# Scan input in a PSUM bank, one scan per state, and the pair sums dealt out anew over VectorE, GpSimd and TensorE

## The chip, the cores and the metric

The kernel runs on one core of a Trainium2 chip. The metric is the device time of one execution in microseconds; lower is better.

## The reference, cut to what matters

The whole is a two-block model over a batch of 128 sequences of 32 tokens of width 256, with a context of 257 tokens each. The change lies in the first half of the kernel, which computes, in one pass over the batch, a cross-attention, the projections and the selective scan of block 0, and beside them the keys and key-value sums that the linear attention of block 1 will need from the context:

```python
attn = softmax(einsum(c @ wq, layernorm(x) @ wk)); x = x + attn @ V          # L0_xattn
gate = sigmoid(x @ W_gate.T + b_gate)                                        # L0_attn, x after layernorm
x_proj, delta_proj = split(x @ W_in.T + b_in); delta = relu(delta_proj)
h_t = h_(t-1) * exp(A * delta_t) + (x_t * delta_t) * B_mat                   # 16 states for each of 512 channels
y_t = h_t @ C[0] + x_t * D_vec;  out = (gate * y) @ W_out.T + b_out
k = relu(ctx @ Wk + bk) / scale; k = k**3 * |k| / |k**3|                     # L1_xattn
kv = einsum('bhjc,bhjd->bhcd', k, ctx @ Wv); ksum = k.sum(axis=2)
```

## The kernel before, in words

Everything is written out by hand: five instruction streams (SyncE for the loads, TensorE, ScalarE, VectorE, GpSimd) that meet only at semaphores. The first loop has 37 steps (G = 0 to 36). A step works on up to four things at once, and the function `stages` names them:

- A = G, a group of 4 sequences (128 tokens): attention scores (`pe_scores`), softmax, values, and the keys of its 4 sequences b = 0 to 3 (`pe_keys`, drained by `dve_keys` into `kcube`, squared on ScalarE by `act_square`, cubed on GpSimd by `pool_cube`, scaled by `act_normalise`). A exists in steps 0 to 31.
- C = G - 1, the group before: what is left of its keys and their products with the context (`pe_gram`), the products with the value weights (`pe_finish`), the key sums (`pe_key_sums`, then `pe_sums`, which turns them), which VectorE adds to `kv_all` and `ks_all`.
- J = G - 4, one scan block: 128 channels by 512 tokens (16 sequences). There are 32 of them, so J exists in steps 4 to 35. TensorE projects `delta`, `x` and `gate` (`pe_project`, all three through one bank `ps_p`). Then there are 8 pairs q = 0 to 7 of states; ScalarE writes a pair's decays exp(A delta) into `abuf[q % 2]` (`act_decay`), VectorE runs the recurrence (`dve_scan`), and the pairs are summed to y.
- Z = J - 1: the last pairs of the block before, which are scanned at the start of the step, and its result `yg`.

In the kernel before, one `TENSOR_TENSOR_SCAN` runs over 1024 elements, both states of a pair. Its second input is the product u = x * delta in SBUF: for the pairs in `BY_POOL` (1, 2, 3, 5, 7) first scaled by ScalarE with the state's weight into `gP`, summed later by GpSimd (`pool_add`); for the pairs in `BY_PE` (0, 4, 6) the unscaled `u2`, whose two halves are equal, so that VectorE has to copy it once; TensorE sums these with diagonal weights (`pe_states`). Each stream is in order: whatever stands behind a waiting instruction waits too.

Every fourth step (g = 0) also has the output projection of 4 finished blocks (`pe_out` on TensorE, `dve_out` on VectorE), and every fourth (g = 3) the queries of the next four groups (`pe_queries`, `act_query`).

A second loop follows (from about 1500 us on), which the change leaves as it is.

Of the kernel before, what the change touches and what calls it, by code (L numbers as in the profile page):

```python
# [15 lines left out]
P = 128  # L16
# [15 lines left out]
BY_POOL = (1, 2, 3, 5, 7)  # L32
BY_PE = tuple(q for q in range(NPAIR) if q not in BY_POOL)
# [90 lines left out]
def loop1(nc, a, outer, alloc, g):  # L124
# [11 lines left out]
    with stack:  # L136
# [48 lines left out]
        delta = sb("delta", [P, TS])  # L185
        u2 = sb("u2", [P, 2, TS])
        dx = sb("dx", [P, TS])
        gate = sb("gate", [P, TS])
        abuf = [sb(f"abuf{i}", [P, 2, TS]) for i in range(2)]
        gL = [sb(f"gL{i}", [P, 2, TS]) for i in range(2)]  # L190
        gP = [sb(f"gP{i}", [P, 2, TS]) for i in range(2)]
# [9 lines left out]
            "pj_full pj_act pj_dve delta_ready dx_ready u_ready u2_ready gate_ready decay_ready uw_ready scan_done y_full pacc_done "  # L201
# [190 lines left out]
def main1(nc, a, v):  # L392
    (ident, ones, nhalf, roots, kv_all, ks_all, cx, cT, m_qk, wv, w_k, wv1, w_pT, w_oT, kbias, ones_b, epi, bout, a_neg, w_st, d_vec,
     b_x, b_dl, b_gh, db_x, left_n, shifted, pairmask, diag, kcube, ksq, junk, s26, rat, rk, Gs, kvt, kse, xcur, xT, qT, bst, mv0, mv1,
     ve0, ve1, rstd0, rstd1, nbias, mx, negm, rsum, rinv, pr, plm, pT, o_sb, oT, lnh, xb, hT, delta, u2, dx, gate, abuf, gL, gP, yac, yg) = (
# [3 lines left out]
            "ve0 ve1 rstd0 rstd1 nbias mx negm rsum rinv pr plm pT o_sb oT lnh xb hT delta u2 dx gate abuf gL gP yac yg").split())  # L399
# [155 lines left out]
    def pe_states(pe, J, q):  # L555
# [3 lines left out]
        pe.wait_ge(S["scan_done"], NPAIR * J + q + 1)  # L559
        if k == 0 and J:  # L560
            pe.wait_ge(S["y_read"], J)
        for i in range(2):
            last = pe.matmul(ps_y[:, :], diag[:, J % CB, 2 * k + i, :], gL[k % 2][:, i, :], start=(k == 0 and i == 0),  # L563
                             stop=(k == NPE - 1 and i == 1))
# [24 lines left out]
    def pe_step(pe, G):  # L589
# [3 lines left out]
        if A is not None:  # L593
            pe_scores(pe, A)
        if J is not None:
            pe_project(pe, "delta", J)
        if A is not None:
            pe_keys(pe, A, 0)
# [3 lines left out]
        if Z is not None:  # L602
            pe_states(pe, Z, 6)
# [3 lines left out]
        if A is not None:  # L607
# [34 lines left out]
        if J is not None:  # L642
            pe_states(pe, J, 0)
# [8 lines left out]
        if A is not None:  # L652
            pe_gram(pe, A, 0)
        if C is not None:
            pe_sums(pe, C)
# [9 lines left out]
        if A is not None:  # L665
            pe.wait_ge(S["lnh_ready"], A + 1)
            for dc in range(DC):
                last = pe.transpose(ps_m[:, dc * P:(dc + 1) * P], lnh[:, dc * P:(dc + 1) * P], ident[:, :])
            last.then_inc(S["hT_full"], 1)
        if J is not None:  # L670
            pe_states(pe, J, 4)
# [1219 lines left out]
```

## Time and profile before

| | us |
|---|---|
| median of three runs (lowest, highest) | 2345.69 (2336.03, 2345.74) |
| the profiled execution, its own time | 2347.52 |
| its span in the trace | 2345.7 |
| VectorE busy in the span | 1783.0 |
| ScalarE busy | 1478.5 |
| GpSimd busy | 1419.3 |
| TensorE busy (matmul) | 1900.3 |

The span runs from the first to the last recorded instruction. The profiled execution's own time is 1.8 us longer. Busy times are sums over the span; a TensorE that is busy is not one at its peak.

### The profile page before, as it was taken

What the parts mean: (1) busy time and instruction counts of PE and PEld (TensorE: products, weight loads), DVE (VectorE), ACT (ScalarE), POOL (GpSimd) and SP (SyncE); (2) the same over time, 40 slices, a digit from 0 to 9 for tenths busy, and PEclk for the clock granted to TensorE, in tenths of its full rate; (3) what the DMA queues carried; (4) which work ended last, traced back from release to release, by engine and by line L of the source; (5) the groups of instructions that cost most, each with busy time, mean ns of one, the idle gap of its engine ahead of it and who ended that gap; (6) DMA issues with size and microseconds to landing.
All of it is one profiled execution on the core that took longest, in us unless ns stands there. A gap on an engine that the chain in (4) does not pass through costs nothing. (4 is left out here: it accounts for less than half of the span.)

```text
span 2345.7 us, 41366 instructions
## 1 busy us (share of the span) xinstructions
PE 1900.3 (81%) x14355; PEld 1251.0 (53%) x14355; DVE 1783.0 (76%) x2721; ACT 1478.5 (63%) x3431; POOL 1419.3 (61%) x1300
## 2 busy tenths in 40 slices
PE   4897898898898888898898864357888888989874
PEld 2554455555554554555555531246666666767653
DVE  3348888887887888888878889545788888888863
ACT  2457776776776777767767766213566566666554
POOL 1436766666666666666666666325767767777651
PEclk8999999999999999999999987678889989899975
DMA  7221122111111111121121110100000000000000
GB/s 189 96 86 57 41 66 66 46 65 64 57 52 64 57 54 62 57 75 41 57 66 46 33 61 0 51 10 8 10 11 11 13 12 11 11 13 11 9 8 10
DMA packets 48369, 103.19 MB, mean 44 GB/s; under 512 B 6384, under 2 KB 25072, under 8 KB 43376
## 3 DMA queue, kind: packets, MB, share of 16 engines
q1 hardware_dynamic: 48240, 101.57, 13.8%
q8 instruction: 69, 1.13, 0.2%
q14 instruction: 60, 0.49, 0.1%
HBM read 93.03 MB, written 8.52 MB: 43 GB/s over the span
## 5 line engine op out<-in xcount | busy, mean ns | idle before, releaser
L847 POOL TENSOR_TENSOR kcube<-kcube,ksq 128x512 f32<-128x512 f32 x128 | 242.1, 1891 | 405.8 <-ACT ksq L711 405.8
L857 POOL TENSOR_TENSOR yac<-yac,gP 128x1024 f32<-128x1024 f32 x128 | 365.2, 2853 | 74.2 <-DVE gP L928 72.5
L928 DVE TENSOR_TENSOR_SCAN gP<-abuf,gP 128x1024 f32<-128x1024 f32 x128 | 369.8, 2889 | 11.3 <-ACT gP L697 10.3
L682 ACT ACTIVATE abuf<-delta,cols 128x496 f32<-128x496 f32 x512 | 332.1, 698 | 28.9 <-DVE gP L928 19.3
L522 PE MATMUL ps_kv<-kcube,cx 128*128 128x256 f32 x1024 | 248.3, 386 | 61.9 <-ACT kcube L729 41.8
L697 ACT ACTIVATE gP<-u,cols 128x512 f32<-128x512 f32 x320 | 211.9, 711 | 75.8 <-POOL yac L857 75.8
L510 PE MATMUL ps_kv<-w_k,cT 128*128 128x256 f32 x1024 | 255.3, 392 | 0.0
L522 PEld LDWEIGHTS ps_kv<-kcube,cx 128*128 128x128 f32 x1024 | 191.3, 191 | 118.6 <-ACT kcube L729 53.4
L928 DVE TENSOR_TENSOR_SCAN gL<-abuf,u 128x1024 f32<-128x1024 f32 x96 | 239.5, 2495 | 11.6 <-ACT abuf L682 10.9
L563 PE MATMUL ps_t<-gL,diag 128*128 128x512 f32 x384 | 209.5, 673 | 42.5 <-DVE gL L928 35.7
L576 PE MATMUL ps_kv<-hT,w_pT 128*128 128x512 f32 x384 | 191.9, 624 | 25.8 <-ACT delta L758 23.1
L510 PEld LDWEIGHTS ps_kv<-w_k,cT 128*128 128x128 f32 x1024 | 184.0, 189 | 48.8 <-issue 29.0
L938 DVE TENSOR_TENSOR kcube<-ps_kv,epi 128x512 f32<-128x512 f32 x128 | 87.5, 684 | 130.7 <-PE ps_kv L510 130.7
L718 ACT ACTIVATE junk<-kcube 128x256 bf16<-128x256 f32 x256 | 103.6, 406 | 84.5 <-POOL kcube L847 84.4
L563 PEld LDWEIGHTS ps_t<-gL,diag 128*128 128x128 f32 x384 | 76.5, 213 | 127.3 <-issue 77.3
L729 ACT ACTIVATE kcube<-kcube,rk 128x256 f32<-128x256 f32 x256 | 108.7, 495 | 43.4 <-POOL rk L841 43.4
L837 POOL TENSOR_TENSOR rat<-s,roots 128x8 f32<-128x8 f32 x64 | 105.9, 1655 | 32.9 <-ACT junk L718 32.9
L576 PEld LDWEIGHTS ps_kv<-hT,w_pT 128*128 128x128 f32 x384 | 70.9, 194 | 101.7 <-issue 63.6
L737 ACT ACTIVATE Gs<-ps_kv 128x512 f32<-128x512 f32 x128 | 74.9, 585 | 74.6 <-PE ps_kv L522 74.2
L1447 PE MATMUL ps_t<-pjT,gT 128*128 128x256 f32 x512 | 117.7, 384 | 0.0
L1576 POOL TENSOR_TENSOR kTm<-kTe,mask 128x1024 f32<-128x1024 f32 x32 | 92.4, 2888 | 36.9 <-ACT kTe L1486 36.9
L1050 DVE SCALAR_TENSOR_TENSOR nbias<-mv,rstd 128x1 f32<-128x1 f32 x32 | 65.0, 2030 | 60.5 <-POOL rstd L880 60.5
(312 smaller groups left out, 4439.4 us busy)
## 6 DMA issues: line engine op xcount, KB each, us to landing
cT<-in_h_ctxT SPq DMA_DIRECT2D x32, 1028.0 KB, 4.9
cx<-in_ctx SPq DMA_DIRECT2D x32, 1024.0 KB, 5.5
xT<-in_h_xT SPq DMA_DIRECT2D x8, 512.0 KB, 3.8
xcur<-in_x SPq DMA_DIRECT2D x32, 128.0 KB, 2.0
x_mid<-xb SPq DMA_DIRECT2D x16, 256.0 KB, 2.2
x_c<-x_mid SPq DMA_DIRECT2D x32, 128.0 KB, 2.0
out<-y SPq DMA_DIRECT2D x32, 128.0 KB, 1.7
kv_all<-vleft SPq DMA_DIRECT2D x8, 256.0 KB, 11.1
```

Source lines behind the costliest of these rows:

```text
L510: last = pe.matmul(bank[:, j * D:(j + 1) * D], cT[G % 2][:, b, dc, j * P:(j + 1) * P], w_k[:, dc, :], start=False, stop=(dc == DC - 1), sk ...
L522: last = pe.matmul(ps_g[:, dc * D:(dc + 1) * D], cx[G % 2][:, b, j, dc * P:(dc + 1) * P], kcube[N % RING][:, j, :], start=(j == 0), stop=( ...
L563: last = pe.matmul(ps_y[:, :], diag[:, J % CB, 2 * k + i, :], gL[k % 2][:, i, :], start=(k == 0 and i == 0), stop=(k == NPE - 1 and i == 1))
L576: last = pe.matmul(ps_p, w_pT[:, dc, r * P:(r + 1) * P], hT[s % 2][:, dc, :], start=(dc == 0), stop=(dc == DC - 1))
L682: last = act.activation(abuf[q % 2][:, i, :].rearrange("p (b t) -> p b t", t=T)[:, :, 1:T], delta[:, :].rearrange("p (b t) -> p b t", t=T) ...
L697: last = act.activation(gP[k % 2][:, i, :], u2[:, 0, :], ACT.Copy, scale=w_st[:, J % CB, 2 * q + i:2 * q + i + 1])
L729: last = act.activation(t[:, j, :], t[:, j, :], ACT.Copy, scale=rk[k % 2][:, 2 * i + j:2 * i + j + 1])
L837: pool.tensor_tensor(rat[p][:, :], s26[p][:, :], roots[:, :], ALU.pow).then_inc(S["rat_ready"], 1)
L847: pool.tensor_tensor(t[:, :, :], t[:, :, :], ksq[:, :, :], ALU.mult).then_inc(S["k3_ready"], 1)
L857: pool.tensor_tensor(yac[:, :, :], yac[:, :, :], gP[k % 2][:, :, :], ALU.add).then_inc(S["pacc_done"], 1)
L928: dve.tensor_tensor_scan(dst[:, :, :].rearrange("p i n -> p (i n)"), aa, src[:, :, :].rearrange("p i n -> p (i n)"), 0.0, ALU.mult, ALU.ad ...
L1447: last = pe.matmul(ps_c1[:, 0:D], gT[:, f, :], W["pjT"][:, f, :], start=(f == 0), stop=(f == FC - 1))
```

## The change

- **u in PSUM.** The product u is written by VectorE into a PSUM bank of its own (`ps_u`, the bank that held the attention scores), and all sixteen scans of a block read it there, unscaled. The copy of u is gone. The scores move into the bank of the key sums (`ps_c2`, `ps_s = ps_f`), so they and the key sums now wait for each other.
- **One scan per state.** `dve_scan` issues two scans of 512 elements with a semaphore step each; ScalarE's decays signal by halves too.
- **Weights afterwards.** For the pairs that GpSimd sums, ScalarE scales the scanned states in place (`act_weigh`, two passes a pair, after the scan) and no longer u before it.
- **The pairs dealt out anew.** Pair 0 is summed by VectorE (two `SCALAR_TENSOR_TENSOR` into `dx`, which GpSimd then adds), pairs 1 to 6 by GpSimd (`yac` and three `gP` buffers), pair 7 by TensorE.
- **Order.** Several pieces stand elsewhere in their streams, and `delta` has two buffers.

```diff
-BY_POOL = (1, 2, 3, 5, 7)
-BY_PE = tuple(q for q in range(NPAIR) if q not in BY_POOL)
+BY_POOL = (1, 2, 3, 4, 5, 6)
+BY_PE = tuple(q for q in range(1, NPAIR) if q not in BY_POOL)
...
-    ps_s, ps_m, ps_f, ps_y = v["ps_s"], v["ps_m"], v["ps_c2"], v["ps_t"]
+    ps_u, ps_m, ps_f, ps_y = v["ps_s"], v["ps_m"], v["ps_c2"], v["ps_t"]
+    ps_s = ps_f
...
 def pe_scores(pe, G):
+        if G >= 2:
+            pe.wait_ge(S["ks_added"], G - 1)
...
 def pe_key_sums(pe, G):
+        if G + 1 < NG:
+            pe.wait_ge(S["p_ready"], G + 2)
...
+    def pool_home(q):
+        k = BY_POOL.index(q)
+        return yac if k == 0 else gP[(k - 1) % 3]
 def act_decay(act, J, q):
-        if q >= 2 or J:
-            act.wait_ge(S["scan_done"], NPAIR * J + q - 1)
...
+            if q >= 2 or J:
+                act.wait_ge(S["scan_done"], NST * J + 2 * q + i - 3)
...
+    def act_weigh(act, J, q):
+
+        t = pool_home(q)
+        for i in range(2):
+            act.wait_ge(S["scan_done"], NST * J + 2 * q + i + 1)
+            last = act.activation(t[:, i, :], t[:, i, :], ACT.Copy, scale=w_st[:, J % CB, 2 * q + i:2 * q + i + 1])
+        last.then_inc(S["scaled"], 1)
...
 def pool_add(pool, J, q):
-        pool.wait_ge(S["scan_done"], NPAIR * J + q + 1)
         k = BY_POOL.index(q)
+        pool.wait_ge(S["scaled"], NADD * J + k + 1)
...
 def dve_scan(dve, J, q):
+            elif k >= 4:
+                dve.wait_ge(S["pacc_done"], NADD * J + k - 2)
...
-        dve.tensor_tensor_scan(dst[:, :, :].rearrange("p i n -> p (i n)"), aa, src[:, :, :].rearrange("p i n -> p (i n)"), 0.0,
-                               ALU.mult, ALU.add).then_inc(S["scan_done"], 1)
+        for i in range(2):
+            dve.wait_ge(S["decay_ready"], NST * J + 2 * q + i + 1)
+            dve.tensor_tensor_scan(dst[:, i, :], abuf[q % 2][:, i, :], ps_u[:, :], 0.0, ALU.mult, ALU.add).then_inc(S["scan_done"], 1)
...
-            dve.wait_ge(S["pj_dve"], dve_took("x", J))
-            dve.tensor_copy(u2[:, 1, :], u2[:, 0, :]).then_inc(S["u2_ready"], 1)
...
+        if J is not None:
+            dve.wait_ge(S["pj_act"], act_took("x", J))
+            for i in range(2):
+                dve.wait_ge(S["scan_done"], NST * J + i + 1)
+                if i:
+                    dve.wait_ge(S["dx_summed"], 2 * J + 1)
+                dve.scalar_tensor_tensor(out=dx[:, :], in0=g0[:, i, :], scalar=w_st[:, J % CB, i:i + 1], in1=dx[:, :],
+                                         op0=ALU.mult, op1=ALU.add).then_inc(S["dx_summed"], 1)
```

TensorE's stream at the start of an ordinary step, before (`ps_s` scores, `ps_kv` keys, projections or context products, `ps_t` the sum of states, `ps_m` transposes):

```order
L498 MATMUL ps_s<-cT,qT 32x257 x8
L576 MATMUL ps_kv<-hT,w_pT 128x512 x2
L507 MATMUL ps_kv<-kbias,ones_b 128x512
L510 MATMUL ps_kv<-w_k,cT 128x256 x4
L576 MATMUL ps_kv<-hT,w_pT 128x512 x2
L563 MATMUL ps_t<-gL,diag 128x512 x2
L522 MATMUL ps_kv<-kcube,cx 128x256 x4
L613 MATMUL ps_m<-ident,pr 128x128 x2
```

And in the changed kernel, from the turned key sums that close the step before:

```order
L557 MATMUL ps_c<-ident,kse 128x128 x2
L501 MATMUL ps_c<-cT,qT 32x257 x8
L510 MATMUL ps_kv<-kbias,ones_b 128x512
L513 MATMUL ps_kv<-w_k,cT 128x256 x4
L604 MATMUL ps_m<-ident,lnh 128x128 x2
L525 MATMUL ps_kv<-kcube,cx 128x256 x4
L581 MATMUL ps_kv<-hT,w_pT 128x512 x4
L525 MATMUL ps_kv<-kcube,cx 128x256 x4
L621 MATMUL ps_m<-ident,pr 128x128 x2
```

The projection of `delta` stood second and now stands behind the keys, the transposes of `lnh` and a context product; `delta` and `x` follow each other with nothing between (x4). The scores now write `ps_c`.

VectorE's stream at the end of an ordinary step, before (`kcube` the keys' drain, `kv_all` and `ks_all` the sums of group C):

```order
L928 SCALAR_TENSOR_TENSOR gL<-abuf,u 128x1024
L1050 SCALAR_TENSOR_TENSOR nbias<-mv,rstd 128x1
L938 TENSOR_TENSOR kcube<-ps_kv,epi 128x512
L1057 SCALAR_TENSOR_TENSOR kv_all<-kvt,pairmask,kv_all 128x128
L1062 TENSOR_TENSOR ks_all<-ks_all,ps_c 128x8
L1064 SCALAR_TENSOR_TENSOR kv_all<-kvt,pairmask,kv_all 128x128
L928 SCALAR_TENSOR_TENSOR gP<-abuf,gP 128x1024
L900 BN_STATS bst<-xcur 128x6
```

And in the changed kernel (the scans are the rows of line 942; `ps_s` is here the name of the bank that holds u):

```order
L942 SCALAR_TENSOR_TENSOR gP<-abuf,ps_s 128x512 x2
L951 TENSOR_TENSOR kcube<-ps_kv,epi 128x512
L1070 SCALAR_TENSOR_TENSOR kv_all<-kvt,pairmask,kv_all 128x128
L1079 SCALAR_TENSOR_TENSOR nbias<-mv,rstd 128x1
L942 SCALAR_TENSOR_TENSOR gP<-abuf,ps_s 128x512 x2
L1089 TENSOR_TENSOR ks_all<-ks_all,ps_c 128x8
L1091 SCALAR_TENSOR_TENSOR kv_all<-kvt,pairmask,kv_all 128x128
L910 BN_STATS bst<-xcur 128x6
```

The addition to `ks_all`, which lets the next scores go, stood ahead of the scans of pair 5 and now stands behind them.

GpSimd's stream from the start of a step, before and then in the changed kernel (`yac<-yac,gP` adds a pair, `kcube` cubes the keys of one sequence):

```order
L841 TENSOR_TENSOR rk<-rat 128x4
L857 TENSOR_TENSOR yac<-yac,gP 128x1024 x2
L847 TENSOR_TENSOR kcube<-kcube,ksq 128x512 x2
L837 TENSOR_TENSOR rat<-s_0,roots 128x8
L841 TENSOR_TENSOR rk<-rat 128x4
```

```order
L849 TENSOR_TENSOR rk<-rat 128x4
L865 TENSOR_TENSOR yac<-yac,gP 128x1024
L855 TENSOR_TENSOR kcube<-kcube,ksq 128x512
L865 TENSOR_TENSOR yac<-yac,gP 128x1024 x2
L855 TENSOR_TENSOR kcube<-kcube,ksq 128x512
L845 TENSOR_TENSOR rat<-s_0,roots 128x8
```

Two adds of block Z now stand behind the first cube of the step, whose squares come from ScalarE.

## Rows read from the trace of the kernel before

**Rows 1.** The page's busy times, share of the span and instructions of each engine.

```profile
PE 1900.3 (81%) x14355; PEld 1251.0 (53%) x14355; DVE 1783.0 (76%) x2721; ACT 1478.5 (63%) x3431; POOL 1419.3 (61%) x1300
```

**Rows 2.** Busy time by engine, 300 to 1400 us, then granted clock and DMA.

```profile
300.00:1400.00 1100.00, 946.25 (x4946) 574.31 (x4944) 898.33 (x942) 796.75 (x1946) 712.15 (x403) 0.98 0.18 57
```

**Rows 3.** Timeline of VectorE, 800 to 983 us: start, duration, instruction, idle before.

```profile
801.01 4.03 DVE L928 TENSOR_TENSOR_SCAN gP<-abuf,gP 128x1024 f32<-128x1024 f32 x1
...
805.20 0.74 DVE L978 SCALAR_TENSOR_TENSOR u<-ps_kv,cols,delta 128x512 f32<-128x512 f32 x1
805.97 1.80 DVE L981 COPY u<-u 128x512 f32<-128x512 f32 x1
808.03 2.29 DVE L928 TENSOR_TENSOR_SCAN gL<-abuf,u 128x1024 f32<-128x1024 f32 x1 [0.25 <-ACT abuf L682]
...
811.28 0.68 DVE L999 TENSOR_TENSOR yg<-ps_t,yac 128x512 f32<-128x512 f32 x1
...
826.14 2.27 DVE L928 TENSOR_TENSOR_SCAN gL<-abuf,u 128x1024 f32<-128x1024 f32 x1
...
834.20 0.15 DVE L1062 TENSOR_TENSOR ks_all<-ks_all,ps_c 128x8 f32<-128x8 f32 x1
...
853.79 0.68 DVE L999 TENSOR_TENSOR yg<-ps_t,yac 128x512 f32<-128x512 f32 x1
...
982.67 0.68 DVE L999 TENSOR_TENSOR yg<-ps_t,yac 128x512 f32<-128x512 f32 x1
```

**Rows 4.** Timeline of GpSimd, 800 to 831 us.

```profile
800.53 2.36 POOL L857 TENSOR_TENSOR yac<-yac,gP 128x1024 f32<-128x1024 f32 x1
...
821.04 1.26 POOL L854 TENSOR_TENSOR yac<-yac,dx 128x512 f32<-128x512 f32 x1
...
826.13 4.43 POOL L857 TENSOR_TENSOR yac<-yac,gP 128x1024 f32<-128x1024 f32 x1
```

**Rows 5.** Timeline of TensorE, one step; the last row is from the first steps.

```profile
795.13 1.08 PE L498 MATMUL ps_s<-cT,qT 128*32 128x257 f32 x16
...
798.37 2.00 PE L510 MATMUL ps_kv<-w_k,cT 128*128 128x256 f32 x8
800.20 1.88 PE L576 MATMUL ps_kv<-hT,w_pT 128*128 128x512 f32 x4
...
803.64 1.89 PE L522 MATMUL ps_kv<-kcube,cx 128*128 128x256 f32 x8
...
102.53 1.99 PE L522 MATMUL ps_kv<-kcube,cx 128*128 128x256 f32 x8 [2.56 <-ACT kcube L729]
```

**Rows 6.** Timeline of ScalarE, 797 to 809 us.

```profile
797.48 1.32 ACT L697 ACTIVATE gP<-u,cols 128x512 f32<-128x512 f32 x2
798.71 0.67 ACT L758 ACTIVATE delta<-ps_kv,cols 128x512 f32<-128x512 f32 x1
800.62 1.71 ACT L729 ACTIVATE kcube<-kcube,rk 128x256 f32<-128x256 f32 x4 [1.25 <-POOL rk L841]
802.23 0.55 ACT L766 ACTIVATE pr<-ps_s,negm,rstd 128x257 f32<-128x257 f32 x1
...
806.02 0.78 ACT L773 ACTIVATE dx<-ps_kv,db_x,cols 128x512 f32<-128x512 f32 x1 [3.15 <-issue]
806.70 1.29 ACT L682 ACTIVATE abuf<-delta,cols 128x496 f32<-128x496 f32 x2
...
808.70 0.58 ACT L737 ACTIVATE Gs<-ps_kv 128x512 f32<-128x512 f32 x1
```

**Rows 7.** Timeline of TensorE: the output projection, busy before and after idling.

```profile
689.73 3.62 PE L586 MATMUL ps_kv<-w_oT,yg 128*128 128x256 f32 x16
...
1489.64 6.00 PE L586 MATMUL ps_kv<-w_oT,yg 128*128 128x256 f32 x16 [5.32 <-DVE yg L1003]
```

**Rows 8.** Timeline of VectorE, two of the last scan steps.

```profile
1430.40 0.67 DVE L999 TENSOR_TENSOR yg<-ps_t,yac 128x512 f32<-128x512 f32 x1
...
1460.16 0.67 DVE L999 TENSOR_TENSOR yg<-ps_t,yac 128x512 f32<-128x512 f32 x1
```

More of the change, by code:

```diff
@@ L394, in main1 @@
      b_x, b_dl, b_gh, db_x, left_n, shifted, pairmask, diag, kcube, ksq, junk, s26, rat, rk, Gs, kvt, kse, xcur, xT, qT, bst, mv0, mv1,
-     ve0, ve1, rstd0, rstd1, nbias, mx, negm, rsum, rinv, pr, plm, pT, o_sb, oT, lnh, xb, hT, delta, u2, dx, gate, abuf, gL, gP, yac, yg) = (
+     ve0, ve1, rstd0, rstd1, nbias, mx, negm, rsum, rinv, pr, plm, pT, o_sb, oT, lnh, xb, hT, delta, g0, dx, gate, abuf, gL, gP, yac, yg) = (
         v[k] for k in (
@@ L562, in pe_states @@
         for i in range(2):
-            last = pe.matmul(ps_y[:, :], diag[:, J % CB, 2 * k + i, :], gL[k % 2][:, i, :], start=(k == 0 and i == 0),
+            last = pe.matmul(ps_y[:, :], diag[:, J % CB, 2 * k + i, :], pe_home(J, q)[:, i, :], start=(k == 0 and i == 0),
                              stop=(k == NPE - 1 and i == 1))
@@ L594, in pe_step @@
             pe_scores(pe, A)
+            pe_keys(pe, A, 0)
+        if C is not None:
+            pe.wait_ge(S["lnh_ready"], C + 1)
+            for dc in range(DC):
+                last = pe.transpose(ps_m[:, dc * P:(dc + 1) * P], lnh[:, dc * P:(dc + 1) * P], ident[:, :])
+            last.then_inc(S["hT_full"], 1)
+            pe_gram(pe, C, 1)
         if J is not None:
             pe_project(pe, "delta", J)
-        if A is not None:
-            pe_keys(pe, A, 0)
         if J is not None:
             pe_project(pe, "x", J)
-        if Z is not None:
-            pe_states(pe, Z, 6)
         if C is not None:
@@ L615, in pe_step @@
             pe_keys(pe, A, 1)
+        if Z is not None:
+            pe_states(pe, Z, 7)
         if C is not None:
@@ L801, in act_step @@
             act_decay(act, J, 3)
-        if J is not None:
+            act_weigh(act, J, 1)
             act_decay(act, J, 4)
@@ L1058, in dve_step @@
                                      in1=kv, op0=ALU.mult, op1=ALU.add).then_inc(S["kv_half"], 1)
+        if g == 0 and sc >= 2:
+            dve_out(dve, sc - 2, 1)
+        if A is not None:
+            dve.wait_ge(S["x_rstd"], A + 1)
+            if A:
+                dve.wait_ge(S["lnh_ready"], A)
+            dve.scalar_tensor_tensor(out=nbias[:, :], in0=mv1[:, 0:1], scalar=-1.0, in1=rstd1[:, :], op0=ALU.mult,
+                                     op1=ALU.mult).then_inc(S["nbias_ready"], 1)
+        if J is not None:
+            dve_scan(dve, J, 5)
+        if C is not None:
+            kv = kv_all[:, C * GB:(C + 1) * GB, :, :].rearrange("p b c e -> p (b c) e")
+            kvn = kvt[:, :, :, :].rearrange("p b c e -> p (b c) e")
             dve.wait_ge(S["kst_full"], C + 1)
```

131 lines of the change are left out of this document (54 added, 77 removed).

## The prediction, made before the changed kernel was run

> **What bounds the kernel now.** The busy times of the page come first [rows 1]: TensorE 81%, VectorE 76%, and no engine full. The stretches then give the first loop in its steady part [rows 2]: in 1100 us TensorE is busy for 946 and VectorE for 898, at a granted clock of 0.98. To make steps of that I took two rows of VectorE that come once a step, the first addition to `yg` [rows 3]: 811.28 to 853.79 is 42.5 us for an ordinary step, and 811.28 to 982.67 is four steps, 42.85 on the mean, with the step that has the output projection and the one that has the queries. In 42.85 us TensorE is busy for 946.25/1100 of it, 36.9, VectorE for 35.0, ScalarE for 31.0 and GpSimd for 27.7. So no engine alone makes the step; it is what they cost each other.
>
> The timelines show one such cost. GpSimd's addition starts at 800.53 and lasts 2.36; VectorE's scan starts at 801.01 and takes 4.03, where the scan at 808.03 takes 2.29 [rows 3, 4]. It began in earnest when GpSimd was done at 802.89: 2.15 us more. The other way round, the addition at 826.13 takes 4.43 instead of 2.36, beside a scan that starts at 826.14 and lasts 2.27 [rows 3, 4]. So one waits out the other's whole instruction. The copy of u, 1.80 us at 805.97, pays the same. But u's product at 805.20, whose one input comes from PSUM, takes 0.74 with an addition of GpSimd beside it, and the drains from PSUM aren't stretched either.
>
> **The change, part by part.** *Taken away.* The copy, 1.8 us; TensorE's sums for two of three pairs, four matmul records of 512 columns each, 1.88 as the projection of the same size [rows 5], 3.8 us a step; and the waiting of seven or eight scans on GpSimd. The trace has no scan that reads PSUM. Its cost is bounded below by half of 2.29 for half the elements, 1.15, and above by 2.29 for each half (no gain from halving). I take 2.35 for a pair, as the product from PSUM (0.74) costs what operations from SBUF of this size do.
>
> The Trainium skill ("SBUF — State Buffer", the section on its two sides) calls the read and write ports that VectorE and GpSimd share an exclusive lock, held for an instruction, and needed by VectorE only with two SBUF inputs or in a two-port mode; by that rule the scans leave the contest altogether, and the trace agrees for other operations. A step in which only that contest counted would be shorter by it, and nothing given back, which is rival 2.
>
> *Added.* ScalarE has 12 scaling passes where it had 10, 1.32 a pair [rows 6]: 1.3 us more, of 31 in a step of 42.85. GpSimd has one pair more, 2.36. VectorE has two products into `dx`, 0.7 each (as the product at 805.20, 0.74 [rows 3]), and both their inputs are in SBUF. None of this fills an engine: VectorE and ScalarE come to some 32 us, TensorE to 33.
>
> *Moved, with new waits.* This decides. The scores now wait for `ks_added`, which VectorE does after the scans of pair 5. In the trace it is done at 834.20, ahead of that pair [rows 3]. So the loop closes: scores, the projection of `delta` (now fifth in TensorE's step), ScalarE, first scan, all scans in order, `ks_all`, next scores. Before, the scores could go once TensorE came to them. I lay out one ordinary step from the rows, from the scores' start at 0, less the 0.1 by which neighbours overlap:
>
> - TensorE: scores 1.0, keys with their bias 2.15, transposes 0.3, context product 1.8, `delta` 1.95: 7.2 [rows 5]. ScalarE drains it, 0.67: 7.9; only then can `x` be projected, through the same bank.
> - ScalarE in its order: scaling of pair 5 of the block before 1.2, a Gs drain 0.5, normalising four halves 1.6, softmax with its read 0.65: 11.8 [rows 6]. VectorE: the small ones 0.35, product u 0.75: 12.9. ScalarE: `dx` 0.8, first half of the decays 0.65: 14.35. Here the first scan starts.
> - VectorE: scan 2.35, keys' drain 0.6, copy of the transposes 0.5: 17.8. Now the product into `dx` wants two SBUF inputs. GpSimd has waited for ScalarE's first squares (14.85 to 15.75), cubed until 17.1 (1.26 [rows 4]) and started on an addition. So the product stands until 19.5, runs until 20.2, and GpSimd's second addition goes until 22.55; the second product until 23.25; the three operations on `yg` (0.7 each), with the second cube between, until 25.95; `o_sb` 26.3.
> - VectorE without a stop: scan 2.25, two drains 0.95, two scans 4.55, the statistics and copies 1.75, scan 2.25, drain 0.65, `kv_all` 0.85 (0.5 of it behind an addition), `nbias` 0.1, scan 2.3, `ks_all` 0.15: 41.9 (by their unrounded lengths), and the scores can start.
>
> Another chain meets this one: VectorE's scan of pair 6 needs a `gP` buffer that GpSimd frees at about 5.7, so that pairs 6 and 7 end at 11.7, just ahead of the softmax. It costs nothing while the first is as long.
>
> So an ordinary step takes 41.9 instead of 42.5: what is won on scans, copy and contest comes back at the front and around `dx`. The projection step is 4.3 longer (its second half waits for VectorE's addition, and the last keys stand behind that: 46.2); the query step 2.55 longer, 44.45 (one query projection waits for ScalarE behind `lnh`).
>
> *The clock.* In this step TensorE has nothing from 36.1 to 41.9. The trace shows what such a gap does: after 5.32 us idle the output projection takes 6.00 instead of 3.62 [rows 7], 2.4 more, the mark of the lower of two clock levels, 1.2 instead of 2.4 GHz. It falls on the scores to `delta`, all on the loop. After the projection step (2.1 us idle) and the query step (1.9) I expect none. So four steps: 46.2, 41.9, 41.9 + 2.4, 44.45 + 2.4, together 179.3, or 44.8 a step against 42.85: 1.95 more, times 27 steps that have both a group and a block: +53.
>
> *The ends.* Without a group the loop is another: two such steps lie 29.76 apart [rows 8]. There VectorE has 16 scans at 1.14, products, sums and drains 5.1 us, and a gap of 0.7 while ScalarE makes the first decays: 24.0. Five steps, the first with less: -23. In the first steps, one context product now fills 1.8 of the 2.56 that TensorE waits there at 102.53 [rows 5], three times: -5. The second loop stays. Sum against the profiled execution's own 2347.5: +53 - 23 - 5 gives 2372.5, and less 1.8 for the median of the runs **2370**.
>
> **The rivals.**
>
> 1. *The same loop, but the clock holds* (or falls for one step in four only). For it: the loop before is at 0.98 [rows 2], TensorE's idle time included. Against it: 5.8 us is longer than the gap of [rows 7]. Then four steps are 174.5, 43.6 each, +0.76 times 27: 2345.7 + 21 - 28 = **2339**, and with a step 0.5 shorter 2325.
> 2. *VectorE and GpSimd really are set free* (the other side). The place is the products into `dx` and the sums of `yg`: if GpSimd's two additions come before VectorE gets there, because ScalarE's squares come earlier, the 4.6 us of waiting there go, and with them the long idle of TensorE, so the clock stays. The mean step is 43.6 - 4.6 = 39.0, or 41 if half of the wait goes: 27 times -3.85 to -1.85, and -28, from 2345.7: 2214 to 2268, say **2250**. It decides from the point where the first cube starts 2 us earlier than at 15.8. Against it: every piece on ScalarE ahead of the squares is in order behind the late `delta`.
> 3. *More waits than I found.* ScalarE scales a pair only after its scan, and the scan of pair 5 needs GpSimd's addition of pair 2, by my schedule done 0.4 us ahead. If ScalarE is 2 us later everywhere, that wait opens, and the mean step is 47: 27 times 4.15, less 28, gives **2430**.
> 4. *The change does not free the scans*, because PSUM as an input doesn't help or a scan costs more by halves. By the upper bound each pair costs 4.6, 18 us a step: over 2800. The product from PSUM at 0.74 speaks against it; 1 in 100.
>
> The Trainium skill ("TensorE: Matmul & The Clock Gate", the section on the clock gate) says that TensorE's clock is halved when it has been little busy. The gap of [rows 7] agrees. What it would make of the time is the step from rival 1 to the forecast, 2339 to 2370.
>
> **How the numbers follow.** Forecast 0.48; rival 1 0.24; rival 2 0.15; rival 3 0.12; rival 4 0.01. A layout by hand of four engines can be off by a microsecond a step, 27 us in all; so the forecast's own range is 2345 to 2400, that of rival 1 2315 to 2360. For 8 in 10 I go from 2295, between rivals 1 and 2, to 2405: what lies outside is rival 2 and half or more of rival 3. Within 0.5%, some 12 us, a measurement of this kernel can't tell a change from none. Faster by more than that: rival 2 whole and, of rival 1, 0.13, with 0.03 of the forecast: 0.31. Same: 0.10 of rival 1 and 0.11 of the forecast: 0.21. Slower: the rest, 0.48.
>
> **What would show it.** In the changed kernel's trace: scans of 512 elements at 1.2 us whether GpSimd adds or not; TensorE idle before the scores with `ks_all` as what ends it, 4 to 6 us in an ordinary step, and scores and keys of twice the length after; VectorE's products into `dx` at 2 us instead of 0.7, beside GpSimd's additions; the projection of `x` waiting for the drain of `delta`; the last steps at 24 us. I am wrong if the scores start without a wait on `ks_all`, or if scores to scores is under 41; then the loop isn't the one I laid out. If it is over 46 without the clock, a wait of rival 3 is there.

## The result, and the profile of the changed kernel

The changed kernel takes 2355.9 us (median of 6 runs, 2353.6 to 2361.0), the kernel before 2340.4 in its six (2336.0 to 2345.7). The ratio is 1.0066, with a 95% interval of 1.0046 to 1.0086: it is slower by 0.7%, 15.5 us. Forecast were 2370, in a range of 2295 to 2405, and "slower" with a chance of 0.48.

The page's busy times of the changed kernel answer to [rows 1]: TensorE is busy 73 us less, VectorE 80 less, GpSimd 129 less, ScalarE 40 more.

```profile
PE 1826.9 (78%) x14068; PEld 1229.5 (52%) x14099; DVE 1703.2 (72%) x2993; ACT 1518.1 (65%) x3495; POOL 1290.1 (55%) x1332
```

Three engines are busy for less time, and the kernel is slower. (GpSimd adds one pair more than before; its busy time fell because its additions, 2.85 us on the mean before and 2.40 now, and its cubes, 1.89 and 1.38, are hardly stretched any more.) The same stretch as [rows 2], 300 to 1400 us, with the granted clock at 0.93 where it was 0.98:

```profile
300.00:1400.00 1100.00, 880.93 (x4616) 550.61 (x4617) 835.24 (x1148) 812.54 (x1967) 597.14 (x422) 0.93 0.17 55
```

Where the engines stand still is in the table of waits of that stretch. The columns are engine, line, what it waited for, then us in total, times, and the longest:

```profile
POOL kcube L855 <- ACT ksq L710: 390.7, 74, 11.2
DVE gP L942 <- POOL yac L865: 130.8, 25, 5.5
ACT gate L805 <- DVE yg L1021: 108.8, 24, 4.5
PEld ps_c L501 <- issue: 98.5, 50, 5.7
PE ps_c L501 <- issue: 81.0, 24, 5.5
```

The reader is to see two of them. VectorE waits once a step, for over 5 us, until GpSimd frees a `gP` buffer (L942 behind L865). TensorE waits once a step before its scores (L501). "Issue" stands there as the wait isn't put down to any engine, but L501 stands behind `ks_added`: in three steps of every four the scores start 0.10 us after the addition to `ks_all` has ended, and in the fourth, behind the queries, 3.6 us after it. The scan rows, grouped by shape in the same stretch (count, then busy time and mean ns of one, then idle before):

```profile
L942 DVE TENSOR_TENSOR_SCAN gP<-abuf,ps_s 128x512 f32<-128x512 f32 x250 | 287.8, 1200 | 130.8 <-POOL yac L865 130.8
...
L1007 DVE SCALAR_TENSOR_TENSOR dx<-g,cols,dx 128x512 f32<-128x512 f32 x50 | 118.1, 2363 | 2.6
...
L942 DVE TENSOR_TENSOR_SCAN gL<-abuf,ps_s 128x512 f32<-128x512 f32 x50 | 58.0, 1202 | 0.0
```

A scan of 512 elements with u in PSUM (the bank is called `ps_s` there) takes 1.20 us wherever it stands, a pair 2.32: the contest is gone from the scans. It has gone to the products into `dx`, 2.36 us each on the mean where the product u, with one input from PSUM, takes 0.75.

VectorE, the first scan of an ordinary step at 734 us, then from 801 us the end of another and the start of the query step, answers to [rows 3]:

```profile
734.03 2.33 DVE L942 TENSOR_TENSOR_SCAN g<-abuf,ps_s 128x512 f32<-128x512 f32 x2 [1.59 <-ACT abuf L688]
...
801.69 2.32 DVE L942 TENSOR_TENSOR_SCAN gP<-abuf,ps_s 128x512 f32<-128x512 f32 x2
803.93 0.13 DVE L1089 TENSOR_TENSOR ks_all<-ks_all,ps_c 128x8 f32<-128x8 f32 x1
...
810.21 2.33 DVE L942 TENSOR_TENSOR_SCAN gP<-abuf,ps_s 128x512 f32<-128x512 f32 x2 [5.07 <-POOL yac L865]
...
820.15 2.33 DVE L942 TENSOR_TENSOR_SCAN g<-abuf,ps_s 128x512 f32<-128x512 f32 x2 [1.59 <-ACT abuf L688]
...
823.44 4.96 DVE L1007 SCALAR_TENSOR_TENSOR dx<-g,cols,dx 128x512 f32<-128x512 f32 x2
828.33 0.68 DVE L1017 TENSOR_TENSOR yg<-ps_t,yac 128x512 f32<-128x512 f32 x1
```

GpSimd beside it, to be held against [rows 4]; an addition takes 2.36, none 4.43, and only the two beside the products into `dx` are a little stretched (5.13 for both):

```profile
807.82 2.36 POOL L865 TENSOR_TENSOR yac<-yac,gP 128x1024 f32<-128x1024 f32 x1
...
821.49 1.27 POOL L855 TENSOR_TENSOR kcube<-kcube,ksq 128x512 f32<-128x512 f32 x1 [6.35 <-ACT ksq L710]
822.72 5.13 POOL L865 TENSOR_TENSOR yac<-yac,gP 128x1024 f32<-128x1024 f32 x2
```

And TensorE, five scores in turn and what follows two of them, to [rows 5]:

```profile
719.57 1.08 PE L501 MATMUL ps_c<-cT,qT 128*32 128x257 f32 x16 [2.11 <-issue]
...
760.42 1.94 PE L501 MATMUL ps_c<-cT,qT 128*32 128x257 f32 x16 [5.12 <-issue]
...
762.83 3.78 PE L513 MATMUL ps_kv<-w_k,cT 128*128 128x256 f32 x8
...
804.16 1.94 PE L501 MATMUL ps_c<-cT,qT 128*32 128x257 f32 x16 [5.53 <-issue]
806.04 0.60 PE L510 MATMUL ps_kv<-kbias,ones_b 3*128 3x512 bf16 x1
806.57 2.71 PE L513 MATMUL ps_kv<-w_k,cT 128*128 128x256 f32 x8
...
850.04 1.07 PE L501 MATMUL ps_c<-cT,qT 128*32 128x257 f32 x16 [0.73 <-issue]
...
897.08 1.07 PE L501 MATMUL ps_c<-cT,qT 128*32 128x257 f32 x16 [2.11 <-issue]
```

`ks_all` is written from 803.93 to 804.06, and the scores start at 804.16. Those are the forecast's signs: an idle TensorE of 5.5 us before the scores (5.8 said), and behind it scores of 1.94 instead of 1.08 and keys of 3.78 or 2.71 instead of 1.99. Scores to scores the four steps are 40.85 (ordinary, full clock), 43.74 (ordinary, lower clock), 45.88 (queries) and 47.04 (output projection), together 177.5, or 44.4 a step, against 44.8 forecast and 42.85 before.

The balance, by VectorE's first addition to `yg` in the first loop. The last row belongs to the end of the loop, where steps have no group:

```profile
209.14 0.68 DVE L1017 TENSOR_TENSOR yg<-ps_t,yac 128x512 f32<-128x512 f32 x1
...
1360.81 0.68 DVE L1017 TENSOR_TENSOR yg<-ps_t,yac 128x512 f32<-128x512 f32 x1
...
1428.43 0.68 DVE L1017 TENSOR_TENSOR yg<-ps_t,yac 128x512 f32<-128x512 f32 x1
...
1453.79 0.69 DVE L1017 TENSOR_TENSOR yg<-ps_t,yac 128x512 f32<-128x512 f32 x1
```

The first comes 1.3 us earlier than before (210.40); the 26 steps from there to 1360.81 take 1151.7 instead of 1119.4, 1.24 more each, +32.3; the end of the loop, to its last such row at 1501.20 (before 1487.45), takes 140.4 instead of 157.7, -17.3. That makes +13.7, and the medians differ by 15.5. The two profiled executions differ by less, 2354.4 against 2347.5, since the rest of the kernel, which the change doesn't touch, took 851.3 in one and 858.2 in the other.

### The profile page after: what moved, and what is told of

It reads as the page before. It is cut to its first block and busy times, and to the rows that moved or that the text cites. A ratio compares the mean times of both kernels' runs of the same rounds, so it can differ in the third digit from the quotient of the medians.

```text
span 2352.5 us, 41254 instructions
## 1 busy us (share of the span) xinstructions
PE 1826.9 (78%) x14068; PEld 1229.5 (52%) x14099; DVE 1703.2 (72%) x2993; ACT 1518.1 (65%) x3495; POOL 1290.1 (55%) x1332
## 3 DMA queue, kind: packets, MB, share of 16 engines
q1 hardware_dynamic: 48240, 101.57, 13.7%
## 5 line engine op out<-in xcount | busy, mean ns | idle before, releaser
L942 DVE TENSOR_TENSOR_SCAN gP<-abuf,ps_s 128x512 f32<-128x512 f32 x320 | 368.1, 1200 | 147.1 <-POOL yac L865 147.1
L855 POOL TENSOR_TENSOR kcube<-kcube,ksq 128x512 f32<-128x512 f32 x128 | 177.1, 1383 | 510.9 <-ACT ksq L710 510.9
L865 POOL TENSOR_TENSOR yac<-yac,gP 128x1024 f32<-128x1024 f32 x160 | 384.3, 2402 | 18.2 <-ACT gP L697 12.5
L688 ACT ACTIVATE abuf<-delta,cols 128x496 f32<-128x496 f32 x512 | 338.8, 700 | 32.7 <-DVE gP L942 15.8
L513 PE MATMUL ps_kv<-w_k,cT 128*128 128x256 f32 x1024 | 285.7, 427 | 0.0
L697 ACT ACTIVATE gP<-gP,cols 128x512 f32<-128x512 f32 x320 | 211.1, 709 | 0.0
L1007 DVE SCALAR_TENSOR_TENSOR dx<-g,cols,dx 128x512 f32<-128x512 f32 x64 | 138.7, 2166 | 3.3
L501 PE MATMUL ps_c<-cT,qT 128*32 128x257 f32 x512 | 48.3, 509 | 99.7 <-issue 98.9
L942 DVE TENSOR_TENSOR_SCAN g<-abuf,ps_s 128x512 f32<-128x512 f32 x64 | 74.6, 1208 | 52.6 <-ACT abuf L688 52.6
L805 ACT ACTIVATE gate<-ps_kv,cols 128x512 f32<-128x512 f32 x32 | 22.0, 689 | 135.4 <-DVE yg L1021 131.4
L1469 PEld LDWEIGHTS ps_t<-pjT,gT 128*128 128x128 f32 x512 | 99.0, 194 | 15.6 <-issue 0.4
```

Source lines behind the costliest of these rows:

```text
L513: last = pe.matmul(bank[:, j * D:(j + 1) * D], cT[G % 2][:, b, dc, j * P:(j + 1) * P], w_k[:, dc, :], start=False, stop=(dc == DC - 1), sk ...
L697: last = act.activation(t[:, i, :], t[:, i, :], ACT.Copy, scale=w_st[:, J % CB, 2 * q + i:2 * q + i + 1])
L855: pool.tensor_tensor(t[:, :, :], t[:, :, :], ksq[:, :, :], ALU.mult).then_inc(S["k3_ready"], 1)
L865: pool.tensor_tensor(yac[:, :, :], yac[:, :, :], pool_home(q)[:, :, :], ALU.add).then_inc(S["pacc_done"], 1)
L942: dve.tensor_tensor_scan(dst[:, i, :], abuf[q % 2][:, i, :], ps_u[:, :], 0.0, ALU.mult, ALU.add).then_inc(S["scan_done"], 1)
L1007: dve.scalar_tensor_tensor(out=dx[:, :], in0=g0[:, i, :], scalar=w_st[:, J % CB, i:i + 1], in1=dx[:, :], op0=ALU.mult, op1=ALU.add).then_i ...
```

## The experiments

The theory under test: the first chain (scores, `delta`, ScalarE, the scans in order, `ks_all`, scores) sets the step; the idle TensorE lowers the clock; and a second chain (GpSimd's addition of pair 3, scans of pair 6 and 7, the softmax) is almost as long. The rivals: the contest over SBUF only moved and is the whole price, or the second chain is the bound. Each kernel is the changed one (2355.9) with the edit shown, and each ratio is to the kernel before, measured beside it. That kernel's median was 2345.2 to 2345.6 beside the experiments and 2340.4 beside the changed kernel; so a difference to 2355.9 in microseconds is uncertain by about 5, and by the ratios each gain below is some 5 us larger. Steps are counted from here on by VectorE's first addition to `yg`. The changed kernel's four, from 785.95 us on, are 42.4 and 43.7 for the ordinary ones, 44.1 for the query step and 47.3 for the projection step.

**The sums of the keys ahead of the scans of pair 5.** One part of the first chain, a pair of scans, is taken out.

```diff
-        if J is not None:
-            dve_scan(dve, J, 5)
         if C is not None:
...
             dve.tensor_tensor(ks, ks, sums, ALU.add).then_inc(S["ks_added"], 1)
+        if J is not None:
+            dve_scan(dve, J, 5)
```

> The changed kernel, with the addition to ks_all (which lets the next scores go) put back ahead of the scans of pair 5. Theory (the loop from the scores over delta, the scans and ks_all back to the scores sets the step): the scores start 2.2 us earlier, but the second chain (GpSimd's addition of pair 3, scan of pair 6, scan of pair 7, softmax's column) has only 1.6 us of slack in the trace of the changed kernel, so a step is 1.5 us shorter and some steps no longer fall to the lower clock: 27 times 1.5, about 2315, between 2295 and 2330. Rival (GpSimd's chain alone sets the step, the wait on ks_all is only idle time): 2350 to 2358, with TensorE's idle time moved from ahead of the scores to behind them.

Measured: 2323.4 (2320.7 to 2328.0), ratio 0.9906 (0.9888 to 0.9925), inside what was expected. The timeline of TensorE, two ordinary steps, and VectorE's wait in the first:

```profile
745.88 1.08 PE L501 MATMUL ps_c<-cT,qT 128*32 128x257 f32 x16 [2.91 <-issue]
...
786.54 1.08 PE L501 MATMUL ps_c<-cT,qT 128*32 128x257 f32 x16 [2.91 <-issue]
```

```profile
754.14 2.33 DVE L942 TENSOR_TENSOR_SCAN gP<-abuf,ps_s 128x512 f32<-128x512 f32 x2 [5.07 <-POOL yac L865]
```

The place of one addition of 0.13 us is worth 32 us, 1.4%, and decides between slower and faster than before. In the ordinary steps the idle time is 2.91, scores and keys are at the full rate, and the step is 40.66. The first chain lost 2.3 us there, and the clock's loss besides; but these steps got only 1.7 and 3.1 us shorter, and the wait for GpSimd in the second fence stays: that points to the second chain as what sets them now. The query step got 1.4 longer, 45.5, as the scores behind it now run at the lower rate.

**GpSimd's additions ahead of its first cube.** It brings about, by another order, what rival 2 of the prediction supposed.

```diff
             pool_add(pool, Z, 4)
-        if A is not None:
-            pool_cube(pool, A, 0)
-        if Z is not None:
             pool_add(pool, Z, 5)
             pool_add(pool, Z, 6)
         if A is not None:
+            pool_cube(pool, A, 0)
             pool_cube(pool, A, 1)
```

> The changed kernel, with GpSimd's additions of pairs 5 and 6 of the block before put ahead of the first cube of the step instead of behind it. Theory (VectorE's products into dx wait out these two additions, and its first sum for yg waits for them): the products take 0.7 us each instead of 2.2, the step is 3.3 us shorter, and the time is 2356 - 27 * 3.3 = 2267, between 2250 and 2290. Rival (the additions are hidden, VectorE's time there would be spent waiting for something else): above 2335.

Measured: 2301.5 (2299.5 to 2303.4), ratio 0.9815 (0.9791 to 0.9839). The direction is right and the size is six tenths: 54 us instead of 89. Steps are 41.94 and 40.63, 41.51 for the query step and 46.56 for the projection step, 1.7 shorter on the mean where 3.3 was expected. VectorE's timeline shows what was won and what took its place:

```profile
884.13 1.60 DVE L1005 SCALAR_TENSOR_TENSOR dx<-g,cols,dx 128x512 f32<-128x512 f32 x2
...
887.09 1.66 DVE L1019 SCALAR_TENSOR_TENSOR yg<-gate,yg 128x512 f32<-128x512 f32 x1
...
893.05 0.69 DVE L949 TENSOR_TENSOR kcube<-ps_kv,epi 128x512 f32<-128x512 f32 x1 [1.24 <-PE ps_kv L513]
```

The two products take 1.60 instead of 4.96. But VectorE, earlier by 3.4, now meets the cube with its last operation on `yg` (1.66 instead of 0.69, in nearly every step; the operation before it is 0.35 shorter) and in one step of four comes to the keys' drain before TensorE has the keys (1.24). That makes 0.9 us a step of the 1.6 that are missing. The scores of two steps in four stay at the lower rate.

**TensorE kept busy before the scores.** Five products that nobody uses fill its idle time in the two ordinary steps; the order is untouched. The profile has two records for each of them.

```diff
             pe_sums(pe, C)
+        if A is not None and J is not None and g in (1, 2):
+            pe.wait_ge(S["pj_act"], act_took("gate", J))
+            for _ in range(5):
+                pe.matmul(ps_p, ident[:, :], w_pT[:, 0, 0:TS], start=True, stop=True)
```

> The changed kernel, with five unused products of 128 by 512 on TensorE at the end of the two ordinary steps of each four, into the projection bank between its uses: they fill most of the 5.5 us in which TensorE waits for ks_all. They add work and no result. Theory (the lower clock after that wait costs 1.8 us on the loop in half of the steps): scores and keys run at full rate in every step, 13 or 14 steps are 1.8 us shorter, about 2332, between 2325 and 2340. Rival (scores and keys at half rate are hidden by the second chain): 2350 to 2360 though the rows show full rate.

Measured: 2328.6 (2323.7 to 2330.1), ratio 0.9925 (0.9906 to 0.9943).

```profile
745.29 4.46 PE L671 MATMUL ps_kv<-w_pT,ident 128*128 128x512 f32 x10
...
750.58 1.08 PE L501 MATMUL ps_c<-cT,qT 128*32 128x257 f32 x16 [0.84 <-issue]
...
751.90 1.99 PE L513 MATMUL ps_kv<-w_k,cT 128*128 128x256 f32 x8
```

4.46 us of useless work in two steps of four make the kernel 27 us faster: behind it the scores take 1.08 instead of 1.94, and the keys 1.99 instead of 3.78 in the ordinary step and 2.71 in the query step. The clock is not held everywhere: the scores of the projection step, at full rate in the changed kernel, take 1.94 here (and in the kernel with the sums moved). The steps are 40.68, 40.66, 45.45 and 47.31, within 0.03 of those of the kernel with the sums moved. Two edits that share no line end at the same 40.66, which points to a second bound below both.

**GpSimd's addition of pair 3 ahead of its last cube.** The second chain alone.

```diff
             pool_add(pool, J, 2)
+            pool_add(pool, J, 3)
         if A is not None:
             pool_cube(pool, A, 3)
...
-        if J is not None:
-            pool_add(pool, J, 3)
```

> The changed kernel, with GpSimd's addition of pair 3 ahead of the last cube of the step, not behind it. It takes only the second chain away (GpSimd's addition, scan of pair 6). Theory (the chain over ks_all and delta sets the step; the second one only lies under it with 1.6 us of slack): 2350 to 2358, with VectorE's 5 us of waiting moved from the scan of pair 6 to the softmax's column. Rival (the 5 us that VectorE waits ahead of pair 6 are on the path): 2250 to 2330.

Measured: 2351.6 (2346.7 to 2356.6), ratio 1.0027 (1.0017 to 1.0037); to the changed kernel that is 0.2% by the medians and 0.4% by the ratios. In the waits of 300 to 1400 us the scan's 130.8 are gone, and two others, 45.3 and 33.4 before the edit, have most of them:

```profile
DVE rinv L980 <- ACT pr L772: 121.7, 24, 5.6
...
PE ps_c L501 <- issue: 82.7, 24, 5.5
...
DVE kcube L949 <- PE ps_kv L513: 65.9, 24, 5.6
```

So a wait of 130.8 us in the table was worth 4 us of the kernel's time (9 by the ratios): VectorE waits a few rows later for the first chain instead.

**Both: sums and addition moved.**

> Both edits: the addition to ks_all ahead of the scans of pair 5 and GpSimd's addition of pair 3 ahead of the last cube. Theory (two chains of nearly one length; with the first cut, ordinary steps stopped at 40.66 us, which is the second's length): with both cut the ordinary steps go below 40.66, to 39.5 to 40.2, and the time to 2295 to 2318. Rival (40.66 is set by something else, such as ScalarE's order): 2320 to 2328 with ordinary steps of 40.66 again.

Measured: 2296.0 (2292.3 to 2299.4), ratio 0.9786 (0.9767 to 0.9806). The scores of an ordinary step:

```profile
733.35 1.08 PE L501 MATMUL ps_c<-cT,qT 128*32 128x257 f32 x16 [1.56 <-issue]
...
772.38 1.08 PE L501 MATMUL ps_c<-cT,qT 128*32 128x257 f32 x16 [2.91 <-issue]
```

That is 39.03 (40.0 in some ordinary steps), where the first edit alone stopped at 40.66: up to 1.6 under that floor, and inside or 0.5 under the 39.5 to 40.2 expected. The edits are worth 32.5 and 4.3 alone and 59.9 together (37, 9 and 66 by the ratios). That is what two chains of nearly one length look like.

**All three: sums, addition of pair 3, additions ahead of the cube.**

> Three edits: ks_all ahead of pair 5, the addition of pair 3 ahead of the last cube, and the additions of pairs 5 and 6 ahead of the first. Theory: all the waits named so far are gone, ordinary steps of 37 to 38.5 us, the steps with queries and output projection 2 us shorter too: 2215 to 2265. Rival (ScalarE, whose work of 31 to 32 us stands in one order, takes over as soon as one is gone): above 2280.

Measured: 2233.7 (2230.4 to 2235.8), ratio 0.9525 (0.9506 to 0.9545). Four steps are 37.38, 41.49, 44.26 and 37.30, 40.1 on the mean; rival 2 of the prediction had 39 for its full case. The time is inside the 2215 to 2265 expected. In the steady part all the scores are at the full rate; but in two steps of four the clock falls just behind them, and the first keys take 3.4 to 3.6 instead of 1.99.

**And the second half of the output projection behind the last keys.** The same move for TensorE (`pe_out(pe, sc - 2, 1)` from ahead of the last keys to behind `pe_sums`) and for VectorE's addition (to behind the last `kv_all`).

> As the one with three edits, and in every fourth step the second half of the output projection stands behind the last keys and the turned sums on TensorE, and its addition behind ks_all on VectorE. Theory (that step is 4 us longer than an ordinary one because the last keys stand behind a projection that waits for VectorE): 7 steps by 3 to 4 us, 20 to 28 us below the one with three edits. Rival (the projection then lies between the scores and delta and costs there what it saves): within 8 us of it.

Measured: 2209.8 (2207.3 to 2217.1), ratio 0.9429 (0.9406 to 0.9451), 23.9 less than the one above, inside what was expected. The projection step fell from 44.26 to 39.41. The ordinary ones rose, from 37.3 to 38.1 and 38.5, and there one or two of four scores are at the lower rate again:

```profile
847.03 1.94 PE L501 MATMUL ps_c<-cT,qT 128*32 128x257 f32 x16 [3.31 <-issue]
```

**`delta` ahead of the second half of the transposed context product.** The first chain is shortened at its other end.

```diff
-            pe_gram(pe, C, 1)
         if J is not None:
             pe_project(pe, "delta", J)
+        if C is not None:
+            pe_gram(pe, C, 1)
```

> The changed kernel, with the projection of delta ahead of the context product in TensorE's step instead of behind it, so that it is 1.8 us earlier and the product covers its drain. It cuts the first chain at its front and touches neither ks_all nor the idle time ahead of the scores. Theory (one chain through delta and ks_all; the second chain of 40.66 us lies close under it): the ordinary steps that start at the lower clock lose 1.5 us, none goes below 40.6, and TensorE still idles 5 us ahead of the scores: 2325 to 2338. Rival (the front is hidden, only the place of ks_all counts): 2350 to 2358.

Measured: 2329.4 (2326.0 to 2334.7), ratio 0.9936 (0.9918 to 0.9954), as expected: -26.5. The ordinary steps are 41.4 and 41.9, and in TensorE's timeline the scores' idle time and low rate stay:

```profile
789.04 1.94 PE L501 MATMUL ps_c<-cT,qT 128*32 128x257 f32 x16 [5.52 <-issue]
```

So the first chain does run over `delta`. (The query step is 1.6 shorter too, the projection step 0.9 longer.)

**u in SBUF, everything else as changed.** The new bank, halves and waits without the input in PSUM.

```diff
+        u1 = sb("u1", [P, TS])
...
-    ps_u, ps_m, ps_f, ps_y = v["ps_s"], v["ps_m"], v["ps_c2"], v["ps_t"]
+    ps_u, ps_m, ps_f, ps_y = v["u1"], v["ps_m"], v["ps_c2"], v["ps_t"]
```

> The changed kernel, with u in SBUF instead of the PSUM bank, and all else the same (the scores stay in the bank of the key sums). Theory (a scan with two SBUF inputs and a GpSimd instruction wait each other out; PSUM as one input ends that): where a scan now overlaps an addition or a cube, it or GpSimd waits, 2 to 4 us a step, so 2400 to 2460, with scans above 2 us in the rows. Rival (PSUM as a source makes no difference, halves of scans do): 2350 to 2362.

Measured: 2497.8 (2491.7 to 2501.0), ratio 1.0656 (1.063 to 1.0682). The mechanism is the expected one, the size isn't: 142 us slower than with u in PSUM, where at most 104 was expected. Scans and GpSimd's operations of 300 to 1400 us, grouped:

```profile
L943 DVE TENSOR_TENSOR_SCAN gP<-abuf,u 128x512 f32<-128x512 f32 x230 | 313.7, 1411 | 113.9 <-POOL yac L866 113.9
...
L866 POOL TENSOR_TENSOR yac<-yac,gP 128x1024 f32<-128x1024 f32 x114 | 301.7, 2647 | 3.3
...
L846 POOL TENSOR_TENSOR rat<-s,roots 128x8 f32<-128x8 f32 x46 | 114.9, 2497 | 67.6 <-ACT junk L718 67.6
L943 DVE TENSOR_TENSOR_SCAN gL<-abuf,u 128x512 f32<-128x512 f32 x46 | 94.3, 2089 | 0.0
...
L1008 DVE SCALAR_TENSOR_TENSOR dx<-g,cols,dx 128x512 f32<-128x512 f32 x44 | 75.4, 1715 | 2.3
```

The scans of `gL` take 2.09 us each instead of 1.20, those of `gP` 1.41, GpSimd's additions 2.65 instead of 2.41, and even its product of 8 elements a partition 2.50 (1.66 with u in PSUM). The products into `dx` take less, 1.72 instead of 2.36: part of the contest has moved back. That is the prediction's rule from the Trainium skill ("SBUF — State Buffer", the section on its two sides), where the trace agrees: with one PSUM operand neither the scan nor GpSimd waits for the other.

**The same, with the scores back in a bank of their own.** Here the waits that close the first chain are gone as well.

```diff
-    ps_s = ps_f
+    ps_s = v["ps_s"]
...
-        if G >= 2:
-            pe.wait_ge(S["ks_added"], G - 1)
```

> The changed kernel, with u in SBUF and the scores back in a bank of their own, so that neither waits for the key sums. Against the run that only has u in SBUF (2498) it prices the shared bank. Theory (the contest over the SBUF ports costs most there, the shared bank closes the loop over ks_all): the scores start when TensorE comes to them, the loop is then that of GpSimd's chain, 2410 to 2470. Rival (the shared bank is the whole loss and the contest nothing): below 2360.

Measured: 2488.3 (2485.3 to 2490.5), ratio 1.0609 (1.0579 to 1.0639). The time lies outside both ranges of the expectation: the shared bank is worth 10 us here. Outside the projection steps the scores start without any wait and at the full rate,

```profile
798.04 1.07 PE L500 MATMUL ps_s<-cT,qT 128*32 128x257 f32 x16
```

yet ordinary steps are 45.6 with the bank and 45.6 to 46.7 without it, and VectorE still waits 113.8 us for GpSimd's additions. So with u in SBUF something other than the closed loop sets the step; that it is the contest and GpSimd's chain is read from these waits and not shown by a run. The waits' price can't be read from this kernel for the changed one.

**All four edits and `delta` early.** The best version.

> The version with four edits (2210), with delta ahead of the context product as well. Theory: in it VectorE waits 4 to 5 us a step for the softmax, which stands on ScalarE behind delta; delta 1.8 us earlier makes the steps 1 to 1.6 us shorter, 2165 to 2190. Rival (normalising waits for GpSimd's ratios, so the softmax comes no earlier): 2200 to 2212.

Measured: 2198.1 (2194.6 to 2200.3), ratio 0.9374 (0.9346 to 0.9403). It lies between the theory's 2165 to 2190 and the rival's 2200 to 2212, just below the rival's: `delta` early is worth 11.8 here, 26.5 on the changed kernel. VectorE waits for the softmax in its timeline, still 2.4 us where 4 to 5 were put down to it:

```profile
814.41 0.16 DVE L977 RECIPROCAL rinv<-rsum 128x1 f32<-128x1 f32 x1 [2.44 <-ACT pr L771]
```

The change, with its five neighbours put in order, is 6.3% faster than the kernel before; as it was made, 0.7% slower.

## Why the prediction was right, by its steps

- **What is taken away.** Right. Scans 2.32 a pair (2.35 said), unstretched beside GpSimd. In the changed kernel's order, taking PSUM away again costs 142 us; so the gain was there and was given back elsewhere.
- **The closed loop.** Right, and shown: with `ks_added` 2.3 us earlier in VectorE's order, 32.5 us go; with `delta` earlier, 26.5. The laid-out times hold in the rows too: in the ordinary step at full clock the first scan starts 14.46 behind the scores (734.03 against 719.57; 14.35 said), TensorE is idle for 5.1 to 5.5 before the scores (5.8), and the two products into `dx` take 4.96 with the stops in between (5.45). The prediction named scores to scores under 41 as a sign that its loop is wrong. One step of four, 40.85, is under it; as the scores still start 0.10 behind `ks_all` there, it marks the 1 us of the layout below and not another loop.
- **The second chain.** The prediction says it "costs nothing while the first is as long". That is what the move of the addition of pair 3 shows: 0.2% alone, 27 us once the sums are moved.
- **The clock.** The mechanism is right, and so is the size over both steps: 2.4 us was said for each, and it fell in the two steps out of four that were named. In the ordinary one `delta` starts 3.2 later behind the scores than at full clock (8.27 instead of 5.10): scores 0.9, bias 0.2, keys 1.8 (3.78 in the row), transposes and context product the rest. In the query step it is 1.8, as the keys there are at the lower clock only in part (2.71). The ordinary step itself is 2.9 longer (43.74 against 40.85). Rival 1, the clock held, was built for these two steps: it gives 2328.6, inside its 2315 to 2360, with the projection step's scores at the lower rate in exchange.
- **Group-and-block steps.** Here is the mis-sized term: +1.95 a step, +53 over 27 steps, was forecast; measured +1.24, +32.3 over the 26 steps from the first to the last row. About 0.5 of the difference is the changed kernel's steps (44.4 by four, 44.3 by all, against 44.8), 0.2 the steps before, 43.05 on the mean of all 26 and not 42.85 as the four I read. Of the four steps, both ordinary ones were laid out 1.05 too long (40.85 at full clock against 41.9), the query step 0.4; the projection step is 0.8 longer than said (47.04 against 46.2). Up to the products into `dx` the layout holds to 0.1 (they start at 17.75, 17.8 said). The products end at 22.7 instead of 23.25 and `o_sb` at 25.5 instead of 26.3, and from there to the scores it is 15.3, where the forecast counted 15.6 (its listed pieces add up to 15.8).
- **The ends.** The last steps take 25.4 and not 24.0 (before 29.8), so -17 instead of -23. The first steps gave 1.3, not 5.
- **The starting figure.** 2347.5 less 1.8 was 5 us above the median of six, 2340.4; the profiled execution was slower than all six. (Beside the experiments the same kernel's median was 2345.2 to 2345.6.) So the sum was 21 us too high by the steps and 5 by its start, and 9 too low by the ends: 2340.4 + 32.3 - 17.3 - 1.3 gives 2354.1, against 2355.9 measured. That 2370 is off by 14 us and not by 26 is luck: the error of the ends went the other way.
- **The rivals.** Rival 2 (set free) was not the case but could be had: moving the additions ahead of the cube gives 2301.5, and with both chains shortened 2233.7. The bound that it named, the first cube 2 us earlier than at 15.8, wasn't met: at full clock it starts at 15.8, and in the query step's row at 821.49, behind a wait of 6.35 for ScalarE's squares, at 17.3. Rival 3's wait at pair 5 isn't there: VectorE's wait for L865 stands 25 times in 1100 us, once a step, and that is pair 6. Rival 4 is excluded by the scans' 1.20.

Left open: the rest of what moving GpSimd's additions fell short by, 0.7 us a step behind the two new waits, and why u in SBUF costs 142 instead of at most 104. Two half scans with a gap between them let GpSimd take turns inside a pair, as the 2.50 us of its small product may suggest; that is argued, and a kernel with whole scans in the new order wasn't tried.

## What to carry to other kernels

When a buffer is shared anew, look where its releasing operation stands in its engine's order, not at what it costs: 0.13 us of work behind a pair of scans was worth 1.4% of the kernel. A large idle time in the table of waits isn't its price when a second chain of nearly the same length lies beside it: cut both, and expect either cut alone to stop at the other. Here a contest that was taken from the scans settled on the products into `dx`, the next instruction with two SBUF inputs beside GpSimd; look which one that is in your kernel.

## What the runs showed of the hardware

The length of the scores alone doesn't tell whether the clock fell. After 3.30 us idle the scores took 1.07 us in the kernel with three edits, but the keys right behind them 3.38 instead of 1.99:

```profile
860.04 1.07 PE L501 MATMUL ps_c<-cT,qT 128*32 128x257 f32 x16 [3.30 <-issue]
...
861.58 3.38 PE L513 MATMUL ps_kv<-w_k,cT 128*128 128x256 f32 x8
```

In the one with four edits, after 3.31 (its row stands above), the scores took 1.94 and the keys 3.74:

```profile
849.44 3.74 PE L513 MATMUL ps_kv<-w_k,cT 128*128 128x256 f32 x8
```

So the lower level came behind the idle time both times, once just before the scores and once behind them. After 2.90, in the kernel with the sums moved, scores and keys kept the full rate. And where its scores of the projection step took 1.94 after an idle time of only 1.09, the query projection before them, behind an idle time of 3.00, had already taken 2.61 instead of 1.88:

```profile
828.59 2.61 PE L487 MATMUL ps_kv<-xT,m_qk 128*128 128x512 f32 x4 [3.00 <-issue]
832.29 1.94 PE L501 MATMUL ps_c<-cT,qT 128*32 128x257 f32 x16 [1.09 <-issue]
```

In the changed kernel the same projection, behind the same 3.00, took 3.58, and the scores behind it 1.07. What decides just when the level changes, the runs don't say.

And what an operation pays to the contest isn't in proportion to its size: GpSimd's product of 8 elements a partition, 1.66 us with u in PSUM, grew by 0.84 beside scans that read SBUF, more than its addition of 1024 elements did on the mean (0.24). A third of such a row is waiting.
